# Context rounding by column pieces, mask bias on GpSimd, layer 1's key and value products moved forward

## What was changed

The rounding of the context by columns, one ScalarE and one VectorE instruction of 1444 columns before, is done in three pieces, and stands after both query evictions on ScalarE; the first score piece waits for the first context piece and the first query quarter alone. On VectorE the other query remainders come between the first units' score passes. The mask bias is made by GpSimd, ahead of its rounding of `rawn`, which is now by blocks of chunks. Three score pieces of group 1 stand ahead of group 0's loop, six in it (before: four and five). The score pass of group 1 no longer waits for the token mask before its first unit, but before its third. Group 3's last transposes take all 128 rows. The key products and their rounding move into the first steps of group 3 (banks 0 to 2). The value tiles move into the FFN's norm, dummy matmuls stand where the first one was, the folded gate product takes the place of the other two, and dummy matmuls stand where that was. The key stacks' loads can begin once the keys are there and `kst` is set; the last layer-1 weights wait for all of them.

```diff
@@ -52,12 +52,14 @@
+BLOCKS = [(P, 0, 4), (P, 4, 8), (P, 8, FULL), (TAIL, FULL, CHUNKS)]
...
 RING = 3
+FILL0 = (-1, -1, -1, 0, 1, 3, 5, 6, 7)
@@ -140,7 +142,7 @@
-        khi, klo = bias[:, :].bitcast(FP32R), outT[:, 0:SK].bitcast(FP32R)
+        khi, klo = bias[:, :].bitcast(FP32R), early[:, 0:SK].bitcast(FP32R)
@@ -258,15 +260,19 @@
+            if k == 0:
+                pieces = [(1, u, j) for u in range(len(UNITS0[1])) for j in range(NP)]
+                return list(zip(FILL0, pieces))
...
             n = len(pieces)
-            first = 4 if k == 0 else 0
-            return [(m * 8 // n if m >= first else -1, it) for m, it in enumerate(pieces)]
+            return [(m * 8 // n, it) for m, it in enumerate(pieces)]
...
         EXP_LAG = 1
+        C0_STEP = 6
@@ -351,6 +357,8 @@
             sp.wait_ge(mm["f2"], 1)
+            for r in range(ROUNDS):
+                sp.wait_ge(load[f"kst{r}"], 16 * 3 * QUADS)
@@ -395,15 +403,12 @@
                     pe.wait_ge(load["l1att"], 64)
-                wait(pe, k_fin, j - 1)
-                pe.matmul(ps[:, 6 + j % 2, 0:k1 - k0], wck[:, :], rawT[:, k0:k1], start=True, stop=True).then_inc(k_mm, 1)
+                    pe.wait_ge(A0["s_neg"], NP * 13)
+                pe.matmul(ps[:, j, 0:k1 - k0], wck[:, :], rawT[:, k0:k1], start=True, stop=True).then_inc(k_mm, 1)
...
-                if t < 2:
-                    pe.wait_ge(k_fin, NP - t)
-                else:
-                    pe.wait_ge(cv_ok, t - 1)
+                wait(pe, cv_ok, t - 1)
@@ -453,8 +458,8 @@
                     pe.wait_ge(a["q_lo"], min(QP, (col + m - 1) // (4 * S) + 1))
-                if n == 0:
-                    pe.wait_ge(a["t_lo"], 1)
+                if n < NP:
+                    pe.wait_ge(a["t_lo"], n + 1)
@@ -466,16 +471,18 @@
                 wait(pe, a["pt_lo"], tt - RING + 1)
-                for u, rows in enumerate(UNITS0[k]):
-                    last = pe.transpose(ps[0:chunk_rows(c), 3 + tt % RING, u * P:u * P + rows],
-                                        wide[0:rows, slot0(k, u), chunk_start(c):chunk_start(c) + chunk_rows(c)],
-                                        ident[0:rows, 0:rows])
+                for u in range(len(UNITS0[k])):
+                    last = pe.transpose(ps[0:chunk_rows(c), 3 + tt % RING, u * P:(u + 1) * P],
+                                        wide[:, slot0(k, u), chunk_start(c):chunk_start(c) + chunk_rows(c)],
+                                        ident[:, :])
...
                 tt, kr, w = k * CHUNKS + c, chunk_rows(c), sum(UNITS0[k])
+                for n, block_ in enumerate(BLOCKS):
+                    if k == 0 and c == block_[1]:
+                        pe.wait_ge(a["n_lo"], n + 1)
                 if c == 0:
-                    pe.wait_ge(a["n_lo"], 1)
@@ -526,10 +533,12 @@
                         rb0(k)
-                    if k == len(UNITS0) - 1 and s == 5:
+                    if k == len(UNITS0) - 1 and s < NP:
+                        k_piece(s)
+                    if k == len(UNITS0) - 1 and s == C0_STEP:
...
                         pe.wait_ge(a["o_ev"], k)
-                        pe.wait_ge(a["s_neg"], NP * 13)
+                        pe.wait_ge(k_fin, NP)
@@ -544,11 +553,11 @@
             last.then_inc(mm["o0"], 1)
-            k_piece(0)
             mean(1)
-            k_piece(1)
+            cv_tile(0)
             var(1)
-            k_piece(2)
+            cv_tile(1)
+            cv_tile(2)
@@ -563,7 +572,7 @@
             last.then_inc(mm["f2"], 1)
-            cv_tile(0)
+            keep_warm(4, 2)
@@ -588,14 +597,6 @@
             last.then_inc(mm["rt"], 1)
-            cv_tile(1)
-            cv_tile(2)
-            pe.wait_ge(rope, 3)
-            for n in range(4):
-                pe.wait_ge(kbd_ok if n < 2 else kbd_p, n % 2 + 1)
-                pe.matmul(ps[0:S, n, 0:4 * S], qk[:, n // 2, :], kbd[:, 4 * n:4 * n + 4, :], start=False, stop=True)\
-                  .then_inc(sa_s, 1)
@@ -604,6 +605,13 @@
                 last.then_inc(fold_mm, 1)
+            pe.wait_ge(rope, 3)
+            for n in range(4):
+                pe.wait_ge(kbd_ok if n < 2 else kbd_p, n % 2 + 1)
+                pe.matmul(ps[0:S, n, 0:4 * S], qk[:, n // 2, :], kbd[:, 4 * n:4 * n + 4, :], start=False, stop=True)\
+                  .then_inc(sa_s, 1)
...
+            keep_warm(8, 4)
@@ -858,8 +866,6 @@
                     act.activation(xn[:, :, :], src[:, :, :], ACT.Square).then_inc(squared, 1)
@@ -872,7 +878,7 @@
                 act.wait_ge(k_mm, j + 1)
-                act.activation(khi[:, k0:k1], ps[:, 6 + j % 2, 0:k1 - k0], ACT.Copy).then_inc(k_hi, 1)
+                act.activation(khi[:, k0:k1], ps[:, j, 0:k1 - k0], ACT.Copy).then_inc(k_hi, 1)
@@ -897,12 +903,21 @@
                    .then_inc(ev["q0"], 1)
-                if half == 0:
-                    act.wait_ge(load["ctxT"], 16)
-                    act.activation(thi, rawT[:, :], ACT.Copy).then_inc(a["t_hi"], 1)
-            for xq in range(QP):
+            def t0_hi(j):
+                k0, k1 = PIECES[j]
+                act.activation(thi[:, k0:k1], rawT[:, k0:k1], ACT.Copy).then_inc(a["t_hi"], 1)
...
+            def q0_hi(xq):
...
+            act.wait_ge(load["ctxT"], 16)
+            t0_hi(0)
+            q0_hi(0)
+            t0_hi(1)
+            t0_hi(2)
+            for xq in range(1, QP):
+                q0_hi(xq)
@@ -935,6 +950,8 @@
                         pt0_hi(k, s)
+                    if k == len(UNITS0) - 1 and s < NP:
+                        k_hi_piece(s)
@@ -953,9 +970,10 @@
-            norm(1, ACT.Gelu, centre=True, piece=0)
-            k_hi_piece(1)
-            k_hi_piece(2)
+            norm(1, None, centre=True)
+            for t in range(3):
+                cv_out(t)
+            table(ACT.Gelu)
@@ -965,7 +983,6 @@
             norm(2, ACT.Exp, token=0)
-            cv_out(0)
@@ -978,8 +995,9 @@
                                heads[:, :, i, :], ACT.Copy, scale=rtok[0:S, 0:1]).then_inc(ev["vt"], 1)
-            cv_out(1)
-            cv_out(2)
+            for l in range(2):
+                act.wait_ge(fold_mm, l + 1)
+                act.activation(wgate[:, l, 2, :], ps[:, 6 + l, 0:D], ACT.Copy).then_inc(fold_ok, 1)
@@ -991,9 +1009,6 @@
                 act.activation(ptself[:, n, :], ps[0:S, n, 0:4 * S], ACT.Copy).then_inc(sa_pt, 1)
-            for l in range(2):
-                act.wait_ge(fold_mm, l + 1)
-                act.activation(wgate[:, l, 2, :], ps[:, 6 + l, 0:D], ACT.Copy).then_inc(fold_ok, 1)
@@ -1009,8 +1024,6 @@
                 act.wait_ge(b["pv_mm"], CHUNKS * (r + 1))
-                if r == 0:
-                    act.wait_ge(load["kst3"], 16 * 3 * QUADS)
@@ -1116,7 +1127,7 @@
                 dve.wait_ge(k_hi, j + 1)
-                dve.tensor_tensor(klo[:, k0:k1], ps[:, 6 + j % 2, 0:k1 - k0], khi[:, k0:k1].bitcast(FP32), ALU.subtract)\
+                dve.tensor_tensor(klo[:, k0:k1], ps[:, j, 0:k1 - k0], khi[:, k0:k1].bitcast(FP32), ALU.subtract)\
@@ -1130,16 +1141,23 @@
                    .then_inc(q0_odd, 1)
-            dve.wait_ge(a["t_hi"], 1)
-            dve.tensor_tensor(tlo, rawT[:, :], thi.bitcast(FP32), ALU.subtract).then_inc(a["t_lo"], 1)
-            for xq in range(QP):
...
+            def t0_lo(j):
+                k0, k1 = PIECES[j]
+                dve.wait_ge(a["t_hi"], j + 1)
+                dve.tensor_tensor(tlo[:, k0:k1], rawT[:, k0:k1], thi[:, k0:k1].bitcast(FP32), ALU.subtract)\
+                   .then_inc(a["t_lo"], 1)
...
+            def q0_lo(xq):
...
                    .then_inc(a["q_lo"], 1)
-                if xq == 0:
-                    dve.wait_ge(load["mask"], 32)
-                    dve.tensor_scalar(bias[:, :], mask_u8, BIG, -BIG, ALU.mult, ALU.add).then_inc(a["bias"], 1)
...
+            t0_lo(0)
+            q0_lo(0)
+            t0_lo(1)
+            t0_lo(2)
@@ -1150,6 +1168,7 @@
                     wait(dve, a["t_mm"], (g - 1) * CHUNKS)
+                if j == 0 and u == 2 and g == 1:
@@ -1185,6 +1204,8 @@
                     s0_neg(0, u, j)
+                if u < QP - 1:
+                    q0_lo(u + 1)
@@ -1194,6 +1215,8 @@
                         pt0_lo(k, s)
+                    if k == len(UNITS0) - 1 and 0 <= s - 1 < NP:
+                        k_lo_piece(s - 1)
@@ -1202,9 +1225,7 @@
             centre(1)
-            norm(1, "ln_ff_g", "ln_ff_b", src=xc, piece=0)
-            k_lo_piece(1)
-            k_lo_piece(2)
+            norm(1, "ln_ff_g", "ln_ff_b", src=xc)
@@ -1405,13 +1426,14 @@
             a = A0
+            pool.wait_ge(load["mask"], 32)
+            pool.tensor_scalar(bias[:, :], mask_u8, BIG, -BIG, ALU.mult, ALU.add).then_inc(a["bias"], 1)
             pool.wait_ge(load["ctx"], 32)
-            pool.tensor_copy(nhi[:, 0:FULL, :], rawn[:, 0:FULL, :]).then_inc(a["n_hi"], 1)
-            pool.tensor_copy(nhi[0:TAIL, FULL:CHUNKS, :], rawn[0:TAIL, FULL:CHUNKS, :]).then_inc(a["n_hi"], 1)
```

(19 more changed lines are left out.)

## The computation

```python
# layer 0: 16 heads of 64 over 1444 context rows of 128, with a mask
q = layernorm(x) @ Wq * 64 ** -0.5
k, v = split(ctx @ Wkv)
x = x + tanh(attn_gate) * (softmax(where(mask, q @ k.T, -big)) @ v) @ Wo
x = x + tanh(ff_gate) * gelu(layernorm(x) @ W1) @ W2
# layer 1: causal self-attention (rotary, 16 heads of 16), then
ck, cv = split(ctx @ ckv_w)                     # 16 heads of 8
x = x + softmax((rms_norm(x) @ cq_w) @ ck.T) @ cv @ cdense_w
x = x + gated_mlp(rms_norm(x))
# layers 2 and 3: gated attention over the same context
```

## Baseline

| what | value |
|---|---|
| time before, median of 3 runs | 247.04 us (245.94 to 247.61) |
| profiled execution, its own time | 244.66 us |
| its span on the slowest core | 242.9 us (cores 240.3 to 242.9) |
| PE, DVE, ACT, POOL busy | 93%, 57%, 49%, 15% |
| chain that ended last, by engine | PE 69%, DVE 15%, DMA 5%, POOL 3%, ACT 2% |
| 83.8 to 99.6 us (group 3 of layer 0's attention) | PE busy 15.14 of 15.80 us, ACT 7.34, DVE 7.02, clock 1.00 |
| 99.6 to 104.6 us (output product) | PE busy 4.98 of 5.00 us, clock 1.00 |
| 104.6 to 109.1 us (the FFN's norm) | PE busy 3.15 of 4.50 us, clock 1.00 |
| 119.0 to 131.0 us (layer 1's start) | PE busy 11.66 of 12.00 us, clock 1.00 |

### Its profile

The page is one execution under the profiler, slowest core; times in us unless marked ns, Lnnn a source line. Parts: engine busy times, 40 slices in busy tenths (PEclk is TensorE's granted clock), DMA queues, the critical chain, the costliest instruction groups (busy, mean ns, idle before and its releaser), DMA issues.

```text
span 242.9 us, 4356 instructions; the slowest of 8 cores (240.3 to 242.9 us)
## 1 busy us (share of the span) xinstructions
PE 224.8 (93%) x1702; PEld 178.8 (74%) x1702; DVE 139.0 (57%) x341; ACT 119.9 (49%) x245; POOL 35.5 (15%) x53
## 2 busy tenths in 40 slices
PE   7988889999999999879999999998999899999991
PEld 6967678789888777749996775565666499858580
DVE  0369776587587543151328649999980437044534
ACT  3354565755555634352436630255667632136563
POOL 3008530011020040640003009100000000000000
PEclk9999999999999999997999999999999999999997
DMA  5971999800000000203434349910000000000000
GB/s 102 304 175 48 361 338 326 290 1 0 3 0 0 0 3 0 65 1 48 72 63 71 63 70 300 334 52 0 3 3 3 1 1 3 0 0 3 0 0 17
DMA packets 9239, 18.96 MB, mean 78 GB/s; under 512 B 1946, under 2 KB 6402, under 8 KB 8706
## 3 DMA queue, kind: packets, MB, share of 16 engines
q1 hardware_dynamic: 9218, 18.68, 27.4%
HBM read 16.35 MB, written 0.10 MB: 68 GB/s over the span
## 4 chain that ended last, share of the span: by engine, by line
PE 69%; DVE 15%; DMA 5%; POOL 3%; ACT 2%; SPq 2%; issue 2%; DVEq 0%; POOLq 0%; ACTq 0%
PE ps L482 12%; PE ps L390 10%; PE ps L470 7%; PE ps L461 7%; DMA rawn<-in_ctx 5%; PE ps L676 5%; PE ps L690 5%; DVE negmin L1284 4%; PE ps L659 3%; PE ps L809 2%; PE ps L753 2%; PE ps L416 2%; SPq L297 2%; PE ps L544 2%; PE ps L563 1%
## 5 line engine op out<-in xcount | busy, mean ns | idle before, releaser
L918 ACT ACTIVATE pt<-ps 128x384 fp32r<-128x384 f32 (+5 forms) x48 | 23.8, 501 | 30.7 <-PE ps L470 30.1
L482 PE MATMUL ps<-pt,split 128*128 128x384 f32 (+5 forms) x144 | 36.2, 364 | 0.8 <-DVE pt L1176 0.6
L1176 DVE TENSOR_TENSOR pt<-ps,pt 128x384 fp32r<-128x384 f32 (+5 forms) x48 | 27.3, 570 | 15.4 <-ACT pt L918 15.2
L461 PE MATMUL ps<-split,qr 128*128 128x512 f32 (+3 forms) x117 | 31.5, 398 | 1.9 <-DVE negmin L1155 1.6
L1007 ACT ACTIVATE wide<-ps 128x400 f32<-128x400 f32 (+1 forms) x48 | 22.2, 502 | 21.9 <-PE ps L676 21.1
L1284 DVE TENSOR_REDUCE negmin<-ps 100x1 f32<-100x512 f32 (+1 forms) x48 | 28.2, 651 | 1.0 <-PE ps L659 0.8
L1155 DVE CUSTOM_DVE_ANT_0 wide<-ps,bias 128x512 f32<-128x512 f32 (+3 forms) x39 | 24.6, 653 | 6.8 <-PE ps L461 5.6
L482 PEld LDWEIGHTS ps<-pt,split 128*128 128x128 f32 (+1 forms) x144 | 23.9, 188 | 5.3 <-DVE pt L1176 1.5
L470 PE MATMUL ps<-ident,wide 128*128 128x128 f32 (+1 forms) x156 | 25.7, 273 | 0.0
L461 PEld LDWEIGHTS ps<-split,qr 128*128 128x128 f32 (+1 forms) x117 | 19.8, 185 | 5.3 <-DVE qr L1138 1.7
L470 PEld LDWEIGHTS ps<-ident,wide 128*128 128x128 f32 (+1 forms) x156 | 19.4, 136 | 5.0 <-issue 2.0
(11 more groups left out here) (206 smaller groups left out, 331.1 us busy)
## 6 DMA issues: line engine op xcount, KB each, us to landing
early<-in_gu SPq DMA_DIRECT2D x4, 688.0 KB, 8.7
early<-in_w SPq DMA_DIRECT2D x2, 1024.0 KB, 14.5
wqkv<-in_qkv SPq DMA_DIRECT2D x2, 768.0 KB, 16.4
split<-bias SPq DMA_DIRECT2D x32, 45.1 KB
early<-in_down SPq DMA_DIRECT2D x2, 640.0 KB, 11.2
early<-in_wq SPq DMA_DIRECT2D x1, 1024.0 KB, 7.3
early<-in_wo SPq DMA_DIRECT2D x1, 1024.0 KB, 12.0
wgate<-in_wgate SPq DMA_DIRECT2D x2, 512.0 KB, 10.7
```

Source lines behind the costliest of these rows:

```text
L461: last = pe.matmul(dst, w[:, col:col + m], v[:, k0:k1], start=i == 0, stop=i == 2)
L482: last = pe.matmul(ps[:, 6, 0:w], lh[0:kr, c, :], rh[0:kr, tt % RING, 0:w], start=c == 0 and i == 0, stop=c == CHUNKS - 1 and i == 2)
L918: act.activation(pthi[0:kr, tt % RING, 0:w], ps[0:kr, 3 + tt % RING, 0:w], ACT.Copy).then_inc(a["pt_hi"], 1)
L1176: dve.tensor_tensor(ptlo[0:kr, tt % RING, 0:w], ps[0:kr, 3 + tt % RING, 0:w], pthi[0:kr, tt % RING, 0:w].bitcast(FP32), ALU.subtract).then ...
```

## Measured

New time over old: 0.9875, so faster.

| | before | after |
|---|---|---|
| time, median | 246.49 us (244.71 to 247.61, 4 runs) | 241.47 us (240.99 to 243.21, 4 runs) |
| ratio, with its 95% interval | | 0.9875 (0.9827 to 0.9923) |
| profiled execution: span of the slowest core | 242.9 us | 239.5 us |
| median span of the 8 cores | 240.95 us | 238.8 us |

The account below looks back on a forecast made before the run. PE was taken to bound layer 0's attention groups, and the chain context, scores, score pass, exponentials the fill. Fill +0.8, group 3 +2.3, norm and FFN -1.95 were summed to +1.1 us: 248.1 us, range 244.5 to 250.6.

Parts of the forecast that it names:

- the fill: Kernel start up to group 0: later bias and three query remainders, against a dropped 1.14 us token-mask wait; +0.8 us.
- group 3 of layer 0's attention: PE busy 15.14 of 15.80 us; three added key products cost 3.1 us, 0.8 us vanishing in waits; +2.3 us.
- the FFN's norm and first product: After layer 0's attention: mean no longer delayed, value tiles fill PE's idle time, clock stays up; -1.95 us.
- The term for the key products: In group 3: each key product takes 1.05 us, three add 3.1 us, 0.8 us of it lost in waits.
- The bias was priced at 3.4 us: In the fill: estimate for GpSimd's bias over 1444 columns, from 2.98 us for a two-operand pass over 1280; ready near 19.4.
- The -0.3 us for the mean: In the FFN's norm: the first key product no longer delays the mean; -0.3 us.
- The -1.65 us for the clock: FFN's first product: value tiles fill PE's 1.35 idle us; if the clock stays up, 5.44 us shortens by 1.65 us.
- later swaps: Later moves: PE work swapped for about as much PE work where PE waits for VectorE; 0.
- earlier key loads: Loads of the key stacks begin earlier; nothing waited for them, so no gain was counted.
- The strongest way to the other side: Bias in 1.5 us, fill wins 1.0 us, group 3 takes two of three key products free; 244.3 us.

## Looking back

### Why the prediction was wrong

The forecast was 248.1 us, 1.1 us slower than before, from the fill (+0.8), group 3 of layer 0's attention (+2.3), and the FFN's norm and first product (-1.95). The kernel became faster, 241.47 us against 246.49, ratio 0.9875 (0.9827 to 0.9923).

The main cause is the edit that the prediction left out of its sum: in group 3 the last unit's transposes take 128 rows instead of 64. With that edit alone on the kernel before, the ratio was 0.9863 (0.9803 to 0.9922), and group 3 fell from 16.31 to 13.83 us. With it alone undone in the changed kernel, the ratio was 0.9987 (0.9957 to 1.0017), and group 3 rose from 15.48 to 18.72 us. In three pairs of kernels that differ in this edit alone, the median time fell by 2.4, 3.3 and 3.9 us. Each step had held a 0.17 us pause of the weight loader ahead of the 64-row load, and the load behind it could not run ahead of its matmul; a step fell from 1.06 to 0.77 us. With 96 rows the step is 0.77 us too, so it isn't the incomplete array. Nor does a small load pause by itself: 24 loads of 64 columns, one behind the other, had one pause of 0.19 us, ahead of the first. That points to the change between loads of 64 and of 128 rows; no run here has 64-row loads with no 128-row ones among them. The Trainium skill, page "TensorEngine Tiling (Array Packing)", section Tiling Modes, lists a configuration of 64 rows beside that of 128 and says "Mode switching requires drain". By that rule, the traces agree: the pause stands at each such switch and goes with it.

**Group 3, the failed step.** The forecast had +2.3 us, for three key products between the steps and nothing for the rows; the stage came out 0.83 us shorter. The term for the key products was right for the steps that it was read from: with the cut rows the moves cost 2.41 us (16.31 to 18.72). With full rows they cost 1.64 (13.84 to 15.48). The rows, put at nothing without a reason, gave back 3.24. The stage was read as full because PE was busy 15.14 of 15.80 us. But that busy time was longer than the work: with the 64-row loads a step's transposes and its value product count for 0.58 and 0.71 us, without them for 0.49 and 0.69, and the pauses were to be seen on the loader's rows, which the prediction never looked at.

**The fill, wrong in sign.** It was put at +0.8 us; about -1.0 us was measured (with the fill alone the ratio was 0.9935, 0.9894 to 0.9977). The bias was priced at 3.4 us from GpSimd's pass over two tensors; it reads one and took 1.39 us, where GpSimd's one-input rounding of 1280 columns, in the same trace before, took 1.25. The Trainium skill, page "GPSIMD Engine Reference", section "3.1 Elementwise — side-by-side cycle accounting", gives 1.03 cycles per element for light work and 2.6 with two inputs. An estimate from that page, at its 1.2 GHz, is 1.24 us for the bias; the trace has 1.39 us, near it and far from two inputs. Yet it wasn't the bias's new place that paid: with the bias made by VectorE again, the first score pass stood just as far behind the first context piece (3.26 us against 3.25). What paid is the order: the query evictions no longer wait behind the long rounding, and from ScalarE's first eviction to the first score pass it is 6.1 us where it was 7.9. Part of that goes again. From the first score pass to the first transpose, with three query remainders now among the passes, it is 10.9 us on every core; before, it was 9.5 on the two cores where no pass waited for the token mask, and 10.3 to 10.9 on the six where one did. The token mask was a floor there: three cores whose first passes lay 0.38 us apart all made their first transpose at 28.73 to 28.76 us, 2.0 us after GpSimd began the pass that makes the mask. What the order and the later wait for the mask give was not measured apart.

**The FFN's norm and first product, right for the slowest core.** The -0.3 us for the mean was -0.03 at the stage. The -1.65 us for the clock was read from one core's page, and in that trace the 7 other cores ran the product in 3.81 us already, so at the median core the term was nothing. But the time is that of the slowest core. Told by the core's mean granted clock (0.986 or less, as the four traced cores with 5.44 us have it and none of the other 60), the low clock came on 44 of 280 cores in the kernels with the key products around the norm, in 26 of their 35 executions, and on none of 128 cores in the 16 executions with the value tiles there. In the kernel before it was on the slowest core in 12 of 17 executions. In the one pair that differs in the moves alone and was executed side by side it was 13 of 64 cores against 0 of 80. So the moves do keep the clock up; whether it is the tiles, which leave PE 0.20 us idle ahead of the product instead of 0.83, or the key products' absence, no run parts. In the time that gave an estimated 0.9 to 1.1 us: with the cut rows the moves cost 2.41 us in group 3 but 1.3 in the time, with full rows 1.64 but 0.8. It is less than 1.65, as not every execution had such a core and another core then set the time. It is also why the changed kernel with the cut rows was as fast as the kernel before, though its group 3 had lost 2.4 us and its fill won only 1.0.

**The sum, put right**: -1.0 for the fill, -0.8 for group 3 and about -1.0 for the clock give -2.8 us, beside some 3 us by the ratio; the medians, 4 to 5 us apart, leave 1 to 2 us that these terms don't explain.

**The rest** came as said: later swaps and earlier key loads moved nothing (123.02 and 122.97 us from layer 1's first product to the end).

The strongest way to the other side, 244.3 us, came near in two parts, a bias in 1.5 us and a fill that wins 1.0. Its account of group 3, two of three key products for nothing in waits, was wrong: they cost 1.64 us, and the rows paid. Nor does it add up to 244.3: it takes two products off a sum in which 0.8 us of the three had gone already; with one product left at 1.05 us it gives 245.1. (The forecast's own terms add up to +1.15 us, 248.2.)

### What to carry to other kernels

Price every edit of a diff, the one that looks like more work above all: a last tile cut to 64 rows among 128-row ones cost 0.29 us a step here, and full rows with what lies there (the added columns are never read) were free. Where PE seems full, read the weight loader's rows for idle time with no releaser (`<-issue`), before counting on or against room. And read a term on all cores and over several executions before it goes into the sum: a low clock that one core in six or so has is nothing at the median core, yet most often it is the slowest core that has it, and the slowest core is the time.

### What the runs showed of the hardware that was not expected

- A transpose over 96 of 128 rows costs what one over 128 does (group 3 at 15.48 us both ways); over 64 rows among 128-row loads it costs 0.29 us a step, through the pause ahead (0.17 us) and the next load's lost lead, and not through its own load (0.13 us against 0.14).
- While GpSimd made the bias (1.39 to 1.83 us), one of VectorE's passes over two SBUF operands took 1.27 to 1.80 us on all eight cores of the changed kernel, where it takes 0.58 or 0.69 alone.
- With the same program on all cores, the low clock in the FFN's first product came on some cores and not on others: 44 of 280, behind a stretch with PE busy 3.15 of 4.50 us, and none of 128 with the value tiles in that stretch (4.11 of 4.37 us on the slowest core).
